# Eight-layer attention and expert kernel on 8 cores: routing matrices made in A0, the keys' wait one step later, other orders of the last products

## The chip, the cores and the metric

The kernel runs on 8 cores of one Trainium2 chip. Each core takes two of the 16 batches and computes all eight layers on them; the cores exchange nothing. The metric is the device time of the slowest core in microseconds (us). A core has TensorE (PE, with its weight loads as PEld), VectorE (DVE), ScalarE (ACT), GpSimd (POOL), and SyncE (SP), which here only issues DMAs. The engines run their own instruction streams and wait for one another on semaphores.

## The reference

`x` is (16, 128, 256) and `ctx` (16, 128, 64), both float32. Four pairs of layers are applied, each to the layer norm of x and added to x:

```
x = x + attention0(ln(x), ctx) @ Wc + bc     # 16 heads of 16, keys and values are ctx itself     A0, wc
x = x + experts0(ln(x))                      # shared 352 wide + 8 experts of 176, 2 of them taken F0
x = x + attention1(ln(x), ctx)               # 32 heads of 8, keys and values are ctx itself      A1
x = x + experts1(ln(x))                      # shared 256 wide + 32 experts of 128, 8 taken       F1
x = x + causal_attention2(ln(x) @ Wq, ctx @ Wkv) @ Wout                                         # A2
x = x + rms_norm(silu(gate) * up) @ w_proj   # gate, up, proj quantised to three levels           F2
x = x + attention3(ln(x), ctx)               # like attention1                                    A3
x = x + experts3(ln(x))                      # shared 352 wide + 8 experts of 176, 2 taken        F3
```

Every expert is computed for every token and weighted with its routing weight (zero where it isn't taken). In F0 and F3 each expert is 176 wide, so the blocks of 128 hidden units don't coincide with experts; a matrix of ones and zeros says which expert a unit belongs to.

## The kernel before, in words

The 256 tokens of a core are two tiles `t` of 128. The hidden units of an expert layer are worked through in blocks `i` of 128 (14 in F0, 34 in F1, 8 in F2, 14 in F3). For a block PE makes gate and up (`gate_up`, L1475 and L1477: x high part times weights high and low part, x low part times weights high part), ACT takes the silu (L795), DVE multiplies it with up (`mul`, L1123, semaphore `mul`), and two or more blocks later PE makes the down product (`down`, L1516 in F1, L1518 in F0 and F3, L1501 and L1502 in F2). The weights come as blocks of a common list: SP loads a block into WS, ACT rounds it to the high part WH (`split_high`, L664), POOL subtracts to get the low part WL (`split_low`, L543: two instructions of 128x256). Blocks 0 to 3 are split in A0, 4 and 5 beside wc, from 6 on in F0.

In F0 and F3 a block from 2 on is multiplied with its tokens' routing weights before the down product: `weights_to_units` (PE, L1492) multiplies the turned weights with SEL8, and DVE multiplies (`weigh`, L1130, semaphore `sw`). SEL8 is the matrix of ones and zeros named above; `whose_units` (POOL, L553 to L561) makes it with memsets and selects in the small tile WHOSE, and one copy of 128x1792. `group_ones` (POOL, L590 and L593) makes GROUP, which PE needs for the quantised weights. The routing itself is a chain of small DVE instructions, `route`, whose third part (L945 to L993) stands in DVE's queue between `mul(0)` and `mul(1)` of F0. The up product of block i needs the bank that `mul(i - 2)` has read.

In F1 the down products of a block go to one of two banks, and DVE adds them to X (`add`, L1155, two instructions, semaphore `y`): `down(i)` waits until `add(i - 2)` is done, and `add` of block i - 3 stood in DVE's queue behind `mul(i)`. After the loop come one more `add` and, for the last two blocks, L1201 by tile. Then the statistics, POOL's root (L479) and the normalising (L887) lead to the next stage. In F0, F2 and F3 the down products of all blocks gather in one bank for each tile, and the last three blocks were made tile by tile (`last_downs`, L1542 and L1543 in F2, L1549 else), so that `finish` can add tile 0 to X (L1226, L1229) after the semaphore `half` while tile 1 is still being made. F2 also needs the root mean square: `squares` (L1525, L1528) sums the squares on PE, DVE scales (L1214), POOL takes the root (L647), and `finish` uses it. There ACT makes the high part AH of the hidden block (L803) and DVE the low part AL (L1136).

An attention is a written order of steps for each of four units n: T (PE turns the queries, L1354), F (scores for the maxima, L1367, DVE takes them, L1086), R (PE turns the queries with their maxima), S (scores, L1376), P (values, L1393), O (turning back, L1428). ACT copies what was turned (L733, L740) and takes the exponentials (L747). `queries(n)` on DVE is L887, L1035 and L1042 in a row; units 0 and 1 are made ahead, unit 2 behind the maxima of unit 0. The keys of A0 are copied by ACT (L676, semaphore `k2`). Steps K, and other calls of `keep_clock` (L1279), are matmuls whose result nobody uses; they fill PE's waits.

## Time and profile before

| | |
|---|---|
| median of 3 runs | 316.68 us (315.62, 316.68, 317.95) |
| profiled execution | 315.59 us |
| its span on the slowest core | 313.9 us (all cores: 313.1 to 313.9) |
| mean granted TensorE clock, every core | 0.995 |
| PE busy | 294.1 us, 94% |
| DVE busy | 203.9 us, 65% |
| ACT busy | 158.9 us, 51% |
| POOL busy | 129.6 us, 41% |
| DMA | 29.76 MB, mean 95 GB/s |

The span is the time from the first to the last instruction of the core; what the device time has above it lies around the program. PE is busy nearly all the time, but its busy time includes the matmuls of `keep_clock`, so it is not all work. The stages lie about as follows in the span: A0 7 to 26 us, F0 33 to 72, A1 74 to 102, F1 107 to 190, A2 196 to 221, F2 227 to 240, A3 244 to 271, F3 276 to 311.

### The profile page before, as it was taken

Reading aid. Unit: us, or ns where it says so; the run is one execution under the profiler, and the core shown is the slowest. Engines: PE = TensorE matmul, PEld = TensorE weight load, DVE = VectorE, ACT = ScalarE, POOL = GpSimd, SP = SyncE. Lnnn points to the kernel's source line nnn. Section 1 sums busy time; section 2 is a strip of 40 time slices with the busy share of each in tenths; the row PEclk is TensorE's granted clock in tenths of the full one; section 3 lists DMA queues with packets and bytes.
Section 4 is the critical chain, followed back from the end, with each engine's and each line's share of the span. In section 5 each row is a group of like instructions: output and inputs, shape, how many; then the busy total and the mean of one; then the engine's idle time right before and its main releaser. Section 6 shows DMA issues by size and latency. Waiting matters only on the chain.

```text
span 313.9 us, 6213 instructions; the slowest of 8 cores (313.1 to 313.9 us)
## 1 busy us (share of the span) xinstructions
PE 294.1 (94%) x2102; PEld 242.1 (77%) x2102; DVE 203.9 (65%) x527; ACT 158.9 (51%) x338; POOL 129.6 (41%) x218
## 2 busy tenths in 40 slices
PE   6798989999999999999999998999999999999996
PEld 4656988886555799999999986777798555699994
DVE  4645765798943476989989876564576865444232
ACT  3694553762686534566664433566274477343410
POOL 5094985892130016877756562050102221003600
PEclk9999999999999899999999999999999999999999
DMA  6564362865031006677778883000000031003200
GB/s 149 186 142 146 103 158 67 219 180 133 0 102 33 1 19 163 177 200 198 191 173 212 200 205 82 2 2 0 0 3 1 2 100 36 0 5 99 69 0 33
DMA packets 21038, 29.76 MB, mean 95 GB/s; under 512 B 2832, under 2 KB 11408, under 8 KB 20880
## 3 DMA queue, kind: packets, MB, share of 16 engines
q1 hardware_dynamic: 21008, 29.37, 36.4%
q8 instruction: 17, 0.28, 0.4%
q14 instruction: 13, 0.11, 0.1%
HBM read 29.10 MB, written 0.26 MB: 94 GB/s over the span
## 4 chain that ended last, share of the span: by engine, by line
PE 78%; DVE 8%; ACT 6%; issue 5%; DMA 1%; POOL 1%; SPq 0%; DVEq 0%; ACTq 0%; POOLq 0%
PE B L1475 18%; PE B L1516 9%; PE B L1477 9%; PE B L1518 5%; PE B L1279 5%; PE B L1393 4%; PE B L1376 4%; PE B L1367 4%; PE B L1354 3%; PE B L1428 2%; PE B L1472 2%; DVE QX L1086 2%; PE B L1335 1%; DMA X<-x 1%; PE B L1492 1%
## 5 line engine op out<-in xcount | busy, mean ns | idle before, releaser
L543 POOL TENSOR_TENSOR WL<-WS,WH 128x256 fp32r<-128x256 f32 x124 | 89.1, 743 | 87.2 <-ACT WH L664 86.5
L1475 PE MATMUL B<-XT,WH 128*128 128x256 f32 x496 | 110.6, 303 | 1.3 <-DVE AV L1123 1.3
L1475 PEld LDWEIGHTS B<-XT,WH 128*128 128x128 f32 x496 | 82.8, 191 | 3.3 <-DVE AV L1123 1.5
L795 ACT ACTIVATE SIL<-B 128x256 f32<-128x256 f32 x70 | 27.0, 385 | 76.6 <-PE B L1475 73.1
L1477 PE MATMUL B<-XT,WL 128*128 128x256 f32 x248 | 65.2, 284 | 0.0
L1123 DVE TENSOR_TENSOR AV<-B,SIL 128x256 f32<-128x256 f32 x70 | 29.4, 422 | 34.6 <-PE B L1475 30.0
L1477 PEld LDWEIGHTS B<-XT,WL 128*128 128x128 f32 x248 | 47.6, 192 | 1.1
L1086 DVE TENSOR_REDUCE QX<-B 128x4 fp32r<-128x512 f32 x48 | 31.5, 688 | 15.1 <-PE B L1367 14.4
L664 ACT CAST WH<-WS 128x512 fp32r<-128x512 f32 x62 | 37.7, 617 | 0.0
L1516 PE MATMUL B<-WD,AV 128*128 128x256 f32 x136 | 34.9, 380 | 0.5 <-DVE X L1155 0.5
L747 ACT ACTIVATE EX<-B 128x512 f32<-128x512 f32 x48 | 29.0, 604 | 12.5 <-PE B L1376 8.3
L1279 PE MATMUL B<-KS_A,IDENTR 128*128 128x512 f32 (+1 forms) x124 | 34.6, 397 | 0.0
L479 POOL TENSOR_TENSOR RS<-VE,HALF 128x1 f32<-128x1 f32 x16 | 9.1, 570 | 51.7 <-DVE VE L883 51.7
L1155 DVE SCALAR_TENSOR_TENSOR X<-B,WGT,X 128x256 f32<-128x256 f32 x60 | 26.0, 474 | 0.1
L1516 PEld LDWEIGHTS B<-WD,AV 128*128 128x128 f32 x136 | 23.2, 189 | 3.0 <-DVE AV L1123 0.9
L1279 PEld LDWEIGHTS B<-KS_A,IDENTR 128*128 128x128 f32 x124 | 21.2, 189 | 4.3 <-issue 1.6
L1354 PE MATMUL B<-IDENT,QX 128*128 128x128 f32 x128 | 19.5, 276 | 3.7 <-ACT KS_A L676 1.9
L1518 PE MATMUL B<-WD,AV 128*128 128x256 f32 x88 | 21.9, 379 | 0.0
L1393 PE MATMUL B<-EX,VU_A 128*32 128x128 f32 x384 | 20.4, 285 | 0.7 <-ACT EX L747 0.7
L1354 PEld LDWEIGHTS B<-IDENT,QX 128*128 128x128 f32 x128 | 14.8, 140 | 7.6 <-ACT KS_A L676 2.4
L1376 PE MATMUL B<-QXT,KS_A 128*128 128x512 f32 x40 | 19.7, 492 | 1.0 <-ACT QXT L740 1.0
L1367 PE MATMUL B<-KS_A,QXT 128*128 128x512 f32 (+1 forms) x48 | 16.6, 398 | 1.6 <-ACT QXT L733 0.6
(191 smaller groups left out, 438.2 us busy)
## 6 DMA issues: line engine op xcount, KB each, us to landing
WS<-wb SPq DMA_DIRECT2D x62, 256.0 KB, 3.6
WD<-wb SPq DMA_DIRECT2D x62, 128.0 KB, 3.9
QA<-qw SPq DMA_DIRECT2D x12, 256.0 KB, 4.9
LW<-lw SPq DMA_DIRECT2D x1, 1072.0 KB, 9.8
X<-x SPq DMA_DIRECT2D x2, 128.0 KB, 3.1
out<-X SPq DMA_DIRECT2D x2, 128.0 KB, 2.0
BC<-bias_c SPq DMA_DIRECT2D x1, 128.0 KB, 9.5
CTX<-ctx SPq DMA_DIRECT2D x1, 64.0 KB, 2.2
```

The lines of the kernel that those rows point to most:

```text
L543: last = nc.gpsimd.tensor_tensor(WL[:, idx % RING, cols], WS[:, idx % RAW, cols], WH[:, idx % RING, cols].bitcast(F32), ALU.subtract)
L664: nc.scalar.copy(WH[:, idx % RING], WS[:, idx % RAW]).then_inc(S.whi, 1)
L1086: nc.vector.tensor_reduce(maxima, of_step, AX, ALU.max).then_inc(S.mx, 1)
L1123: nc.vector.tensor_tensor(AV[:, n % HELD], B[2 + n % 2][:, 0:T], SIL[:, n % 3], ALU.mult).then_inc(S.mul, 1)
L1279: nc.tensor.matmul(bank[:, 0:of.shape[1]], by, of, start=True, stop=True)
L1354: last = nc.tensor.transpose(bank[:, tokens(j)], QX[:, n, tokens(j)].bitcast(F32), IDENT[:])
L1376: last = nc.tensor.matmul(B[2 + s % 2][:], KS1[a.keys][:, n, tokens(s)], QXT2[:, n % 2], start=True, stop=True)
L1393: last = nc.tensor.matmul(B[6 + n % 2][bass.ts(j, STRIP), tokens(s)], values_of, EX[:, (q0 + s) % 4, tokens(j)], start=True, stop=True, sk ...
L1475: last = nc.tensor.matmul(bank[:, 0:T], WH[:, k, at], x, start=first, stop=final)
L1477: nc.tensor.matmul(bank[:, 0:T], WL[:, k, at], x, start=False, stop=False)
L1516: last = nc.tensor.matmul(B[4 + n % 2][:, bass.ts(t, D)], hidden, WD[:, idx % RING], start=True, stop=True)
L1518: last = nc.tensor.matmul(B[6 + t][:, 0:D], hidden, WD[:, idx % RING], start=i == 0, stop=i == f.n - 1)
```

## The change

Six edits. (1) POOL makes SEL8 and GROUP in A0, behind a wait for the second unit's queries, instead of between the weight splits that precede F0. (2) PE waits for keys and values behind the first step T of an attention, not ahead of it. (3) In the last block of F1 the `add` of an earlier block stands ahead of `mul`. (4) In F2 DVE instead of ACT makes AH of the last block. (5) `last_downs` goes by block in F3; in F0 one down product of tile 1 is put ahead of the last of tile 0, in F2 two. (6) In F2 DVE's wait for the AH/AL buffer stands first in `low`.

```diff
--- before.py
+++ after.py
@@ -610,6 +610,9 @@
             for t in range(NT):
                 root(0, t)
             values("A0")
+            pool.wait_ge(S.qlo, 2)
+            whose_units()
+            group_ones()
             for idx in range(SPLIT_IN_A0):
                 split_low(idx)
             routers_low()
@@ -624,9 +627,7 @@
                 root(1, t)
             pool.wait_ge(S.ln_xn, xn_at("F0") + NT)
             split_low(SPLIT_IN_A0)
-            group_ones()
             split_low(SPLIT_IN_A0 + 1)
-            whose_units()
             for idx in range(SPLIT_IN_WC, RING):
                 split_low(idx)
             experts(F0)
@@ -799,8 +800,9 @@
                     act.wait_ge(S.mul, n + 1)
                     ge(act, S.sg, i - 2)
                     nc.scalar.activation(SQ_SUM[:] if i == 0 else SQ[:, i % 2], AV[:, n % HELD], ACT.Square).then_inc(S.sq, 1)
-                    ge(act, S.dn, n - 2)
-                    nc.scalar.copy(AH[:, n % 3], AV[:, n % HELD]).then_inc(S.ah, 1)
+                    if i < f.n - 1:
+                        ge(act, S.dn, n - 2)
+                        nc.scalar.copy(AH[:, n % 3], AV[:, n % HELD]).then_inc(S.ah, 1)
 
                 def token_weights():
                     turned = 1 if f is F0 else 2
@@ -1131,8 +1133,11 @@
 
                 def low(i):
                     n = f.step + i
+                    ge(dve, S.dn, n - 2)
+                    if i == f.n - 1:
+                        dve.wait_ge(S.mul, n + 1)
+                        nc.vector.tensor_copy(AH[:, n % 3], AV[:, n % HELD]).then_inc(S.ah, 1)
                     dve.wait_ge(S.ah, i + 1)
-                    ge(dve, S.dn, n - 2)
                     nc.vector.tensor_tensor(AL[:, n % 3], AV[:, n % HELD], AH[:, n % 3].bitcast(F32), ALU.subtract).then_inc(S.al, 1)
 
                 def gather(i):
@@ -1169,6 +1174,8 @@
                     late = [b for b in BETWEEN[i] if b < i] if weighed(f) else []
                     for b in late:
                         weigh(b)
+                    if f is F1 and i == f.n - 1:
+                        add(i - LAG - 1)
                     mul(i)
                     if weighed(f):
                         for b in BETWEEN[i] + AFTER[i]:
@@ -1183,7 +1190,7 @@
                     if f is F1:
                         if i < 4:
                             route(i + 2)
-                        if i >= LAG + 1:
+                        if LAG + 1 <= i < f.n - 1:
                             add(i - LAG - 1)
                     if f is F0 and i == KEYS1_AT - 1:
                         keys("A1")
@@ -1394,9 +1401,10 @@
                                                 start=True, stop=True, skip_group_check=True)
                     last.then_inc(S.pv, 1)
 
-                pe.wait_ge(S.k2, a.keys == "A1" and 2 or 1)
-                pe.wait_ge(S.vu, {"A0": 1, "A1": 2, "A2": 3}[a.keys])
-                for stage, n, s in ORDER[a.name]:
+                for k, (stage, n, s) in enumerate(ORDER[a.name]):
+                    if k == 1:
+                        pe.wait_ge(S.k2, a.keys == "A1" and 2 or 1)
+                        pe.wait_ge(S.vu, {"A0": 1, "A1": 2, "A2": 3}[a.keys])
                     if stage == "T":
                         pe.wait_ge(S.qlo, a.unit + n + 1)
                         pe.wait_ge(S.qhi, a.unit + n + 1)
@@ -1530,27 +1538,40 @@
 
                 def last_downs():
 
-                    for t in range(NT):
+                    if f is F3:
                         for i in range(f.n - 1 - LAG, f.n):
-                            n = f.step + i
-                            if f is F2:
-                                if t == 0:
-                                    if i == f.n - 1:
-                                        squares()
-                                    pe.wait_ge(S.al, i + 1)
-                                w, res = WQ[:, bass.ds(N_GU + i * D, D)], B[6 + t][:, 0:D]
-                                nc.tensor.matmul(res, AH[:, n % 3, tokens(t)], w, start=False, stop=False)
-                                last = nc.tensor.matmul(res, AL[:, n % 3, tokens(t)], w, start=False, stop=i == f.n - 1)
-                            else:
-                                idx = f.w + i
-                                if t == 0:
-                                    pe.wait_ge(S.sw, routed_at(f, i) + 1)
-                                    pe.wait_ge(DSEM[idx % RING], 16 * (idx // RING + 1))
-                                last = nc.tensor.matmul(B[6 + t][:, 0:D], AV[:, n % HELD, tokens(t)], WD[:, idx % RING],
+                            idx = f.w + i
+                            pe.wait_ge(S.sw, routed_at(f, i) + 1)
+                            pe.wait_ge(DSEM[idx % RING], 16 * (idx // RING + 1))
+                            for t in range(NT):
+                                last = nc.tensor.matmul(B[6 + t][:, 0:D], AV[:, (f.step + i) % HELD, tokens(t)], WD[:, idx % RING],
                                                         start=False, stop=i == f.n - 1)
-                            if t:
-                                last.then_inc(S.dn, 1)
-                        if t == 0:
+                                if t == 0 and i == f.n - 1:
+                                    last.then_inc(S.half, 1)
+                            last.then_inc(S.dn, 1)
+                        return
+                    one, two, three = range(f.n - 1 - LAG, f.n)
+                    fill = [(1, one), (1, two)] if f is F2 else [(1, one)]
+                    for t, i in [(0, one), (0, two)] + fill + [(0, three)] + [(1, two), (1, three)][len(fill) - 1:]:
+                        n = f.step + i
+                        if f is F2:
+                            if t == 0:
+                                if i == three:
+                                    squares()
+                                pe.wait_ge(S.al, i + 1)
+                            w, res = WQ[:, bass.ds(N_GU + i * D, D)], B[6 + t][:, 0:D]
+                            nc.tensor.matmul(res, AH[:, n % 3, tokens(t)], w, start=False, stop=False)
+                            last = nc.tensor.matmul(res, AL[:, n % 3, tokens(t)], w, start=False, stop=i == three)
+                        else:
+                            idx = f.w + i
+                            if t == 0:
+                                pe.wait_ge(S.sw, routed_at(f, i) + 1)
+                                pe.wait_ge(DSEM[idx % RING], 16 * (idx // RING + 1))
+                            last = nc.tensor.matmul(B[6 + t][:, 0:D], AV[:, n % HELD, tokens(t)], WD[:, idx % RING],
+                                                    start=False, stop=i == three)
+                        if t:
+                            last.then_inc(S.dn, 1)
+                        elif i == three:
                             last.then_inc(S.half, 1)
 
                 if f is F2:
```

Where the instructions stand now. First POOL, from A0 to the start of F0, where `L553` to `L561` are `whose_units`, `L590` and `L593` `group_ones`, and `L543` the weight splits (lines of the new kernel with +, of before with -):

```order
 L490 MEMSET VU_A 128x8
 L491 COPY VU_A<-CTX 128x8x16
-L543 TENSOR_TENSOR WL<-WS,WH 128x256 x8
-L549 TENSOR_TENSOR RW<-LW,RW 128x96
-L619 TENSOR_TENSOR X<-X,BC 128x256 x2
-L482 MEMSET KS_A 128x2048
...
-L543 TENSOR_TENSOR WL<-WS,WH 128x256 x2
-L590 MEMSET GROUP 128x128
-L593 MEMSET GROUP 64x64 x2
-L543 TENSOR_TENSOR WL<-WS,WH 128x256 x2
 L553 MEMSET WHOSE 128x112
```

The two makers are gone from between the splits; the splits of F0's blocks 4 to 9 now stand in one row behind the roots of the layer norm, and `L561 CAST SEL<-WHOSE 128x1792` stands ahead of the first split of A0.

Second DVE at the end of F1 (`AV<-B,SIL` is `mul`, `X<-B,WGT,X` are the adds), before:

```order
L1123 TENSOR_TENSOR AV<-B,SIL 128x256
L1155 SCALAR_TENSOR_TENSOR X<-B,WGT,X 128x256 x2
L1123 TENSOR_TENSOR AV<-B,SIL 128x256
L1155 SCALAR_TENSOR_TENSOR X<-B,WGT,X 128x256 x4
L1201 SCALAR_TENSOR_TENSOR X<-B,WGT,X 128x256 x2
L879 BN_STATS ST<-X 128x6
```

and now:

```order
L1125 TENSOR_TENSOR AV<-B,SIL 128x256
L1160 SCALAR_TENSOR_TENSOR X<-B,WGT,X 128x256 x4
L1125 TENSOR_TENSOR AV<-B,SIL 128x256
L1160 SCALAR_TENSOR_TENSOR X<-B,WGT,X 128x256 x2
L1208 SCALAR_TENSOR_TENSOR X<-B,WGT,X 128x256 x2
L881 BN_STATS ST<-X 128x6
```

One block's add has moved ahead of the last `mul`.

Third PE at the end of F2 (`B<-WQ,AH` and `B<-WQ,AL` are the two halves of a down product, `B<-ONES,...` are the squares), before:

```order
L1542 MATMUL B<-WQ,AH 128x256
L1543 MATMUL B<-WQ,AL 128x256
L1542 MATMUL B<-WQ,AH 128x256
L1543 MATMUL B<-WQ,AL 128x256
L1525 MATMUL B<-ONES,SQ_SUM 128x2 x2
L1528 MATMUL B<-ONES,SQ 128x2 x2
L1542 MATMUL B<-WQ,AH 128x256
L1543 MATMUL B<-WQ,AL 128x256
```

and now:

```order
L1563 MATMUL B<-WQ,AH 128x256
L1564 MATMUL B<-WQ,AL 128x256
L1563 MATMUL B<-WQ,AH 128x256
L1564 MATMUL B<-WQ,AL 128x256
L1563 MATMUL B<-WQ,AH 128x256
L1564 MATMUL B<-WQ,AL 128x256
L1563 MATMUL B<-WQ,AH 128x256
L1564 MATMUL B<-WQ,AL 128x256
L1533 MATMUL B<-ONES,SQ_SUM 128x2 x2
L1536 MATMUL B<-ONES,SQ 128x2 x2
L1563 MATMUL B<-WQ,AH 128x256
```

Two down products of tile 1 now stand ahead of the squares.

## Rows read from the trace of the kernel before

**Rows 1.** The page: busy time of the engines, and the chain's shares.

```profile
PE 294.1 (94%) x2102; PEld 242.1 (77%) x2102; DVE 203.9 (65%) x527; ACT 158.9 (51%) x338; POOL 129.6 (41%) x218
PE 78%; DVE 8%; ACT 6%; issue 5%; DMA 1%; POOL 1%; SPq 0%; DVEq 0%; ACTq 0%; POOLq 0%
```

**Rows 2.** The chain of waits, start of A0: start us, length us, what.

```profile
7.82 0.59 ACT KS_A L676
8.45 0.67 PE B L1354 x4
```

**Rows 3.** Timeline of DVE, A0: start us, length us, instruction, idle before.

```profile
3.86 0.21 DVE L899 CAST KU<-CTX 128x128 fp32r<-128x128 f32 x1
...
8.07 0.29 DVE L1042 TENSOR_TENSOR QX<-XN,QX 128x128 fp32r<-128x128 f32 x1
...
11.53 0.34 DVE L887 TENSOR_SCALAR XN<-X,MV,RS 128x128 f32<-128x128 f32 x1
```

**Rows 4.** Timeline of PE, A0.

```profile
13.58 1.04 PE L1354 MATMUL B<-IDENT,QX 128*128 128x128 f32 x8
```

**Rows 5.** Timeline of ACT, A0.

```profile
15.46 0.60 ACT L740 CAST QXT<-B 128x512 fp32r<-128x512 f32 x1
```

**Rows 6.** Timeline of POOL, A0 and start of F0.

```profile
15.65 5.67 POOL L543 TENSOR_TENSOR WL<-WS,WH 128x256 fp32r<-128x256 f32 x8 [7.98 <-ACT WH L664]
...
34.79 0.20 POOL L553 MEMSET WHOSE<- 128x112 f32 x1
...
36.89 1.68 POOL L561 CAST SEL<-WHOSE 128x1792 fp32r<-128x1792 f32 x1
```

**Rows 7.** Timeline of DVE, F0.

```profile
36.96 1.64 DVE L985 TENSOR_TENSOR R<-R,R 128x16 f32<-128x16 f32 x1
38.63 0.66 DVE L992 CAST WTS<-R 128x16 fp32r<-128x16 f32 x1
...
39.90 0.74 DVE L1123 TENSOR_TENSOR AV<-B,SIL 128x256 f32<-128x256 f32 x2
...
56.23 0.76 DVE L899 CAST KU<-CTX 128x128 fp32r<-128x128 f32 x1
```

**Rows 8.** Timeline of PE, F0.

```profile
40.36 0.39 PE L1475 MATMUL B<-XT,WH 128*128 128x256 f32 x1 [1.26 <-DVE AV L1123]
```

**Rows 9.** The chain of waits, end of F0.

```profile
70.27 1.13 DVE WQ L1068
```

**Rows 10.** Timeline of PE, end of F1.

```profile
188.32 2.08 PE L1516 MATMUL B<-WD,AV 128*128 128x256 f32 x8 [0.52 <-DVE X L1155]
```

**Rows 11.** Timeline of DVE, end of F1.

```profile
186.97 0.43 DVE L1123 TENSOR_TENSOR AV<-B,SIL 128x256 f32<-128x256 f32 x1 [1.08 <-PE B L1475]
187.31 1.85 DVE L1155 SCALAR_TENSOR_TENSOR X<-B,WGT,X 128x256 f32<-128x256 f32 x4
```

**Rows 12.** The chain of waits, end of F2.

```profile
238.28 0.44 PE B L1525 x4
...
240.22 3.74 PE B L1279 x16
```

**Rows 13.** Timeline of DVE, end of F2 and start of A3.

```profile
242.82 0.29 DVE L1042 TENSOR_TENSOR QX<-XN,QX 128x128 fp32r<-128x128 f32 x1
...
245.61 2.64 DVE L1086 TENSOR_REDUCE QX<-B 128x4 fp32r<-128x512 f32 x4 [0.39 <-PE B L1367]
```

**Rows 14.** Timeline of PE, end of F3.

```profile
308.94 1.99 PE L1549 MATMUL B<-WD,AV 128*128 128x256 f32 x8
```

**Rows 15.** Timeline of SP's queue, end of the program.

```profile
310.13 1.64 SPq L447 DMA_DIRECT2D out<-X  x2
```

**Rows 16.** Timeline of PE, start of F1.

```profile
106.10 0.25 PE L1320 MATMUL B<-RW,XT 128*128 128x32 f32 x1 [0.56 <-ACT XT L697]
```

**Rows 17.** Windows of 1 us: length, busy (count) of PE, PEld, DVE, ACT, POOL; clock, DMA.

```profile
107.00:108.00 1.00, 1.00 (x6) 1.00 (x7) 0.75 (x2) 0.98 (x2) 0.00 (x0) 0.50 0.00 0
...
111.00:112.00 1.00, 1.00 (x11) 1.00 (x10) 0.54 (x3) 0.08 (x1) 0.00 (x0) 1.00 0.00 0
```

## The prediction, made before the changed kernel ran

> **What bounds the kernel now.** I read the page first: PE is busy 94% of the span and holds 78% of the chain of waits [rows 1]. So an edit gains only where PE, on that chain, waits for another engine, or where the chain has left PE. I then followed the chain through the five places that the edits touch, and at each read the timelines of the engines beside it.
>
> At the start of A0 the chain runs through ACT: its second copy of keys ends at 8.41, PE starts the first turn at 8.45, and ACT copies the turned queries when that has ended, at 9.12 [rows 2]. In F0 PE waits 1.26 us for a `mul` [rows 8]. At the end of F1 it waits 0.52 us for an add [rows 10]. At the end of F2 and at the start of A3 it runs through 16 matmuls of `keep_clock` [rows 12]. At the end of F3 the last 8 pieces of down products start anew behind a wait for a product of DVE [rows 14]. Elsewhere the edits touch nothing that the chain holds.
>
> **F0, the makers moved.** In F0 the copy that makes SEL8 ran on POOL from 36.89 to 38.57 [rows 6]. DVE's routing step L985, an instruction on 16 columns, began at 36.96 and lasted 1.64 us, to 38.60: it ended with the copy. L992 behind it lasted 0.66 beside a weight split, and L993 about the same [rows 7]. So `mul(1)` came at 39.90 and PE, which had asked at 40.36 - 1.26 = 39.10, stood still [rows 7, 8]. Without the copy POOL is not idle: the splits of blocks 6 and 7 take its place. Eight of them take 5.67 us in A0 [rows 6], 0.71 each; ACT delivers block 6 at about 36.0, so four splits fill 36.0 to 38.8. If each of L985, L992 and L993 waits for the end of one split, as L992 did, L993 ends at about 38.8 and `mul(1)` begins near 38.8, 1.1 us earlier. PE then waits 0.1 to 0.2 instead of 1.26. **Term: -1.1 us.** From both sides: -1.26 if DVE slips between the splits, -0.5 if each of the three waits 0.2 us more than one split. I take -1.1, the value of L992's own row. What is late next in F0 are waits of 0.2 to 0.3 us for weighed blocks, which move with PE.
>
> **A0, the makers added and the first turn moved.** The first turn needs only the queries of unit 0, which DVE makes ahead of those of unit 1 (finished at 8.07 + 0.29 [rows 3]), so PE can be through with it by about 8.4, and ACT can copy its result right behind the keys at 8.41 instead of 9.12: the start of A0 comes 0.7 us earlier [rows 2]. Against this stands POOL: it now starts the makers at 8.4, when the second unit's queries are done. The copy began 36.89 - 34.79 = 2.1 us behind the first memset [rows 6], so it runs from 10.5 to 12.2. POOL itself has room, since it was idle 7.98 us until 15.65 [rows 6]; the splits stay where they are. But DVE makes the third unit's queries, three instructions from SBUF to SBUF, at 11.53 [rows 3], and with the earlier start at 10.8, inside the copy. A copy of DVE of the same size, L899, took 0.21 us alone [rows 3] and 0.76 beside a split [rows 7]. So I let the queries wait until 12.2: 0.67 later than before. The maxima of unit 1 and the turn R that needs them slide as much. Before, R's turn ended at 13.58 + 1.04 = 14.62 and ACT took it at 15.46, 0.84 later [rows 4, 5], because ACT had other work; 0.67 of that slack is used up, and about 0.15 of the 0.7 us reaches the rest of A0. **Term: -0.15 us**, with -0.7 as one end (the queries are not held) and +0.4 as the other (all POOL instructions to 12.8 hold DVE: 12.8 - 11.53 = 1.27, less the slack of 0.84).
>
> The rule that speaks against this move is in the Trainium skill, page "SBUF — State Buffer", section "SBUF: two separate sides": VectorE and GpSimd share one pair of ports, it is held for a whole instruction, and the other engine stands still. The trace agrees for L985 and L899; by it the A0 term is the -0.15 taken above, and by a mere sharing of bandwidth it would be nearer to -0.5.
>
> **End of F0: 0.** One down product fills PE's short wait for the last weighed block, but DVE's queue is what holds tile 0: L1068 runs from 70.27 to 71.40 [rows 9], and the add to X comes behind it. PE fills the rest with `keep_clock`.
>
> **End of F1.** DVE was idle 1.08 us ahead of the last `mul` at 186.97 [rows 11]; the moved add takes half of the 1.85 us that four of its instructions take, 0.9, and fits, since its product is a block (2.3 us) old. PE's wait of 0.52 [rows 10] goes. The next add then is bound by its down product, which ends at 188.32 - 0.52 = 187.80, instead of by the queue (187.31 + 0.9 = 188.2): 0.4 earlier, and with it the last down product, L1201 and all behind it. **Term: -0.4 us**; ends -0.5 and 0 (if the moved add is late and holds the last `mul`).
>
> **End of F2.** The two down products that are now ahead of the squares are four matmuls of 0.12, so the squares at 238.28 come 0.47 later, and with them the root and the add to X. DVE's extra copy (0.3) is needed only behind the squares and costs nothing. But 240.22 + 3.74 = 243.96 is when PE ends its 16 idle matmuls [rows 12]; the first queries were ready at 243.11 [rows 13] and will be at 243.58. The next place is the first maxima at 245.61, where DVE had 0.39 of slack [rows 13]: 0.47 - 0.39 = 0.08. **Term: +0.05 us**, ends 0 and +0.47. The table load that ACT now begins 0.4 earlier is off the path.
>
> **End of F3.** By block, the last product is needed only behind four others, and PE no longer stands still. Eight pieces with a restart take 1.99 us from 308.94 [rows 14]; twelve without one would end at 310.57 instead of 310.95. Tile 0 leaves at about 310.6 instead of 310.13 [rows 15], close to tile 1 at 311.0, and the two stores may overlap. **Term: -0.3 us**, ends -0.4 and 0.
>
> A1, A2 and A3 had keys and values long before their first turn: 0. The other order of two waits in F2: 0, since both are met.
>
> **Sum:** -1.1 - 0.15 - 0.4 + 0.05 - 0.3 = -1.9 us. The profiled execution took 315.59 with a span of 313.9, so the same execution would take 313.7 with a span of 312.0. It lies 1.1 below the median of the runs, 316.68. Against the median I get **314.8 us**. Its own range, from the terms' ends taken half together, is 314.1 to 315.7.
>
> **The rivals.**
>
> *The clock's low stretch goes (15%).* At the start of F1 the granted clock stood at 0.50, the lower level of 1.2 GHz, from about 106.9 to 110.1, while PE was working: 6 matmuls in a microsecond against 11 at full clock [rows 17]. PE had paused 0.56 us just before [rows 16]. In those 3.2 us it did some 15 matmuls at 0.21 that take 0.12 otherwise: 1.5 us. The edits put this place 1.3 us earlier, and if the clock then doesn't fall, the gain is 1.9 + 1.5 = 3.4: 313.3. For it: it is a single fall in 314 us, at a pause that is no longer than others. Against it: all 8 cores show it, and nothing ahead of F1 shortens the pause.
>
> *The clock falls in more places (18% together).* The same mechanism the other way: entries to F0 and F3 have pauses like that of F1. One more stretch of 1.5 gives -0.4, 316.3 (13%); two of them, at F0 and at F3, give +1.1, **317.8, slower than before** (5%). It decides from the second stretch on, since 1.9 covers one. For it: the three runs lie 1.1 and 1.3 apart, about a stretch each. Against it: PE now pauses less, not more, at each place.
>
> *POOL's splits hold DVE as the copy did (11%).* If L985 to L993 lose most of what the copy gave back, F0 brings 0.4 to 0.5, and the sum is -1.2: 315.5. For it speaks that L992 and L899 both took over 0.6 us beside splits; against it, that neither took longer than one.
>
> *The queries of A0 aren't held (9%).* Then A0 gives -0.7, the sum is -2.5: 314.2.
>
> That the edits don't do what they say I rule out for the orders; the moved waits could turn out idle, which is the last rival's opposite and lies in the range.
>
> **The numbers.** The forecast has 47%. The range that leaves out no more than 2 in 10 runs from 313.0 (the clock's stretch gone) to 316.6 (one more stretch); only the case of two, and scatter of the runs, lie outside. About 1%, 3.2 us, is what a measurement of this kernel tells from no change. Faster by more: 0.15 from the first rival and 0.02 from the others, 0.17. Slower by more: 0.02, from two stretches and more. Within: 0.81.
>
> **What would show it.** F0: L985 to L993 under 0.8 us each, `mul(1)` about 1.1 us nearer to the first matmul of F0, PE's wait there under 0.3. A0: ACT's copy of the first turn right behind the keys; L887 of unit 2 long, or late by the length of the copy; the exponentials behind it not 0.7 but some 0.15 earlier. F1: no PE wait for L1160, the last adds 0.4 nearer to the last gate. F2: squares 0.47 later against the gates, first turn of A3 straight behind `keep_clock`. F3: twelve pieces in a row. The forecast is wrong if the granted clock shows other stretches at 0.5, or if DVE in A0 holds the second unit so long that ACT runs empty.

## The result and the profile after

The changed kernel takes **313.31 us** (median of 4 runs, 313.09 to 313.64) against 316.48 (4 runs, 315.62 to 317.95): a ratio of 0.989 with a 95% interval of 0.9875 to 0.9913. Two further comparisons gave 0.988 (0.985 to 0.992) and 0.990 (0.988 to 0.991). The difference is 3.2 us, just at the bound of 1% that the prediction drew. Forecast were 314.8 in a range of 313.0 to 316.6: the range holds the result, near its lower end, and the forecast is 1.5 us too high. Some executions fall in a slower state of the chip; ratios and intervals leave them out, medians of runs do not.

The page's busy line and chain shares, and the first, second and sixth line of the view of cores (span, mean granted clock):

```profile
PE 295.1 (95%) x2102; PEld 243.3 (78%) x2102; DVE 203.3 (65%) x528; ACT 158.6 (51%) x337; POOL 129.7 (42%) x218
...
PE 75%; DVE 9%; ACT 6%; issue 4%; DMA 2%; POOL 2%; SPq 0%; DVEq 0%; ACTq 0%; POOLq 0%
```

```profile
core 0: 311.7 us, clock 0.994
core 1: 310.4 us, clock 1.000
...
core 5: 311.9 us, clock 0.994
```

Against [rows 1] the work is the same (one instruction went from ACT to DVE), and the span is 2.0 us shorter on the slowest core. In the profile before, all eight cores stood at 0.995. Now three stand at 1.000, so totals can't be compared core by core, but stages can: DVE's statistics of a layer norm (BATCH_NORM_STATS2, 16 of them) stand at the same places in every kernel, and the time from one to another is a stage. The table is worked out so, from the starts in DVE's timeline. The last stage runs to the end of the span. "Fall" is a stretch at 0.50 of the granted clock.

| stage | before | after | step predicted | measured |
|---|---|---|---|---|
| A0 | 22.25 | 22.42 | -0.15 | +0.17 |
| F0, no fall | 43.7 | 42.6 | -1.1 | -1.1 |
| A1 | 31.32 | 31.18 | 0 | -0.15 |
| F1, one fall | 87.93 | 87.47 | -0.4 | -0.45 |
| A2 | 29.13 | 28.97 | 0 | -0.16 |
| F2 and A3 | 41.85 | 41.80 | +0.05 | -0.05 |
| F3 and end | 41.5 | 40.95 | -0.3 | -0.55 |
| sum | | | -1.9 | -2.3 |

The values up to A2 repeat on the cores within 0.05, but for F0 on core 5 (ACT waits 0.4 us for a DMA, which makes it 43.02) and where the clock falls (F0 is 43.64 on cores 2 and 4). F2 with A3 scatters more than it moved (41.83 to 41.96 before, 41.78 to 41.94 after), and so does the last stage (41.34 to 41.53 before, 40.90 to 41.31 after); more on that below.

**F0.** DVE's timeline, slowest core (start us, length us, instruction, idle before):

```profile
37.22 0.26 DVE L987 TENSOR_TENSOR R<-R,R 128x16 f32<-128x16 f32 x1
37.51 0.65 DVE L994 CAST WTS<-R 128x16 fp32r<-128x16 f32 x1
38.20 0.67 DVE L995 TENSOR_TENSOR WTS<-R,WTS 128x16 fp32r<-128x16 f32 x1
38.78 0.74 DVE L1125 TENSOR_TENSOR AV<-B,SIL 128x256 f32<-128x256 f32 x2
```

and PE's:

```profile
39.25 0.39 PE L1483 MATMUL B<-XT,WH 128*128 128x256 f32 x1 [0.24 <-DVE AV L1125]
```

The step that lasted 1.64 us [rows 7] lasts 0.26, the next two are beside splits and stay at 0.65, and PE's wait of 1.26 [rows 8] is 0.24.

**A0.** Timelines of POOL, DVE, ACT and PE in this order:

```profile
10.31 1.68 POOL L561 CAST SEL<-WHOSE 128x1792 fp32r<-128x1792 f32 x1
```

```profile
10.96 1.25 DVE L889 TENSOR_SCALAR XN<-X,MV,RS 128x128 f32<-128x128 f32 x1
11.98 0.33 DVE L1037 TENSOR_SCALAR QX<-X,MV,RS 128x128 fp32r<-128x128 f32 x1
```

```profile
12.24 0.30 ACT L710 CAST QX<-XN 128x128 fp32r<-128x128 f32 x1 [1.23 <-DVE XN L889]
12.45 0.58 ACT L741 CAST QXT<-B 128x512 fp32r<-128x512 f32 x1
```

```profile
13.08 0.51 PE L1383 MATMUL B<-QXT,KS_A 128*128 128x512 f32 x1 [0.71 <-ACT QXT L741]
```

The SEL8 copy holds DVE's XN of unit 2, as foreseen: the next instruction of DVE starts at 11.98, when the copy ends (10.31 + 1.68 = 11.99). But ACT's copy of these queries (L710) waits for that XN, and stands in ACT's queue ahead of the copy of the first turn R (L741), which the first scores S need. That is one turn R sooner than the place where the prediction counted its slack [rows 5].

**F1 and F3.** DVE and PE at the end of F1, PE and SP's queue at the end of F3:

```profile
184.14 1.85 DVE L1160 SCALAR_TENSOR_TENSOR X<-B,WGT,X 128x256 f32<-128x256 f32 x4
186.09 0.42 DVE L1125 TENSOR_TENSOR AV<-B,SIL 128x256 f32<-128x256 f32 x1
```

```profile
185.89 1.89 PE L1524 MATMUL B<-WD,AV 128*128 128x256 f32 x8
187.98 1.10 PE L1524 MATMUL B<-WD,AV 128*128 128x256 f32 x4 [0.20 <-DVE X L1160]
```

```profile
306.40 2.75 PE L1547 MATMUL B<-WD,AV 128*128 128x256 f32 x12
```

```profile
309.21 0.82 SPq L447 DMA_DIRECT2D out<-X  x2
```

PE's wait of 0.52 ahead of eight matmuls [rows 10] is gone; 0.20 is left ahead of the last four. At the end twelve pieces run in a row, and the two stores are issued within 0.82 us, not 1.64 [rows 15]. The second issue ends at 310.03, that is 39.07 us behind the start of the stage; before, it ended at 311.77, 39.40 us behind it. So 0.33 us is gained up to there.

### The profile page after: what moved, and what is told of

It reads as the page before. It is cut to its first block, busy times and chain, and to the rows that moved or that the text cites. A ratio compares the mean times of both kernels' runs of the same rounds, so it can differ in the third digit from the quotient of the medians.

```text
span 311.9 us, 6213 instructions; the slowest of 8 cores (309.6 to 311.9 us)
## 1 busy us (share of the span) xinstructions
PE 295.1 (95%) x2102; PEld 243.3 (78%) x2102; DVE 203.3 (65%) x528; ACT 158.6 (51%) x337; POOL 129.7 (42%) x218
## 4 chain that ended last, share of the span: by engine, by line
PE 75%; DVE 9%; ACT 6%; issue 4%; DMA 2%; POOL 2%; SPq 0%; DVEq 0%; ACTq 0%; POOLq 0%
PE B L1483 16%; PE B L1524 9%; PE B L1485 8%; PE B L1286 7%; PE B L1400 4%; PE B L1383 4%; PE B L1526 4%; PE B L1374 4%; PE B L1361 3%; PE B L1436 2%; PE B L1480 2%; DMA QA<-qw 2%; DVE QX L1088 2%; PE B L1342 1%; ACT EX L748 1%
## 5 line engine op out<-in xcount | busy, mean ns | idle before, releaser
L543 POOL TENSOR_TENSOR WL<-WS,WH 128x256 fp32r<-128x256 f32 x124 | 89.1, 743 | 85.0 <-ACT WH L665 84.5
```

Source lines behind the costliest of these rows:

```text
L543: last = nc.gpsimd.tensor_tensor(WL[:, idx % RING, cols], WS[:, idx % RAW, cols], WH[:, idx % RING, cols].bitcast(F32), ALU.subtract)
```

## The experiments

**First, the parts by themselves**, each with the time of all and the stages that differ. All four ran on one chip. The kernel before took 317.03 there.

**Makers alone.** The kernel before with

```diff
             values("A0")
+            pool.wait_ge(S.qlo, 2)
+            whose_units()
+            group_ones()
```

and the two calls in F0 gone.

> The kernel before with the first edit alone: the routing matrices (SEL8, WHOSE and their helpers) are made on POOL in A0; the first turn still waits for the keys. My theory: F0 becomes shorter by 1.1 us, as in the change, with L987 to L995 of DVE under 0.8 us each. In A0 the SEL8 copy runs from about 10.5 to 12.2 and the queries of unit 2 (due at 11.53) are held by it for about 0.65 us, and through the ACT instruction that reads them A0 becomes 0.3 to 0.7 us longer. Rival one: the slack at ACT's copy of R(1) covers it, A0 changes by 0. Rival two: F0's gain belongs to the order of the first turn and not to the makers, F0 changes by 0. Both theories: A1, A2, A3, F1, F2, F3 unchanged. Sum by my theory: -0.6 us, less or more by 1.5 for each stretch of the clock at 0.5 that goes or comes.

Measured: 314.68 us, ratio 0.992 (0.989 to 0.996). F0 42.6: -1.1 on every core without a fall in it, so its gain belongs to this edit alone. A0 22.28 to 22.32: **+0.03**, where I had +0.3 to +0.7. The number is that of rival one, but the slack that covers the delay lies at ACT's copy of the first R, not of the second. Timelines of DVE and ACT, core 0:

```profile
11.04 0.88 DVE L888 TENSOR_SCALAR XN<-X,MV,RS 128x128 f32<-128x128 f32 x1
```

```profile
11.96 0.30 ACT L710 CAST QX<-XN 128x128 fp32r<-128x128 f32 x1 [0.86 <-DVE XN L888]
12.16 0.58 ACT L741 CAST QXT<-B 128x512 fp32r<-128x512 f32 x1
```

Without the early turn DVE comes to the copy later, is held for 0.5 us only, and L741 starts at 12.16; in the kernel before it started at 12.13 on this core, bound by PE's turn.

**First turn alone.** The kernel before with

```diff
-                pe.wait_ge(S.k2, ...)
-                pe.wait_ge(S.vu, ...)
-                for stage, n, s in ORDER[a.name]:
+                for k, (stage, n, s) in enumerate(ORDER[a.name]):
+                    if k == 1:
+                        pe.wait_ge(S.k2, ...)
+                        pe.wait_ge(S.vu, ...)
```

> The kernel before with the second edit alone: PE waits for keys and values behind the first turn of a stage instead of ahead of it. My theory: A0 becomes 0.5 to 0.7 us shorter, since nothing holds the queries of unit 2 without the makers. A1 and A2 become 0.15 us shorter each, because two waits that are long met no longer stand ahead of the first turn (0.26 behind its queries becomes 0.06); A3, where keep_clock holds the first turn, changes by 0. Rival: the 0.15 us of A1 and A2 in the change came from the other order of the down products ahead of them; then A1 and A2 change by 0 here. A second rival for A0: the early start is lost in the queue of ACT also without the makers, and A0 changes by 0. Sum by my theory: -0.9 us, less or more by 1.5 for each stretch of the clock at 0.5 that goes or comes.

Measured: 315.73 us, ratio 0.9955 (0.992 to 0.9985). A0 21.62 to 21.65 on five cores (-0.6), 21.79 to 22.17 on the three whose queries came later against the keys. A1 31.18, A2 28.97: -0.15 and -0.16, so these belong to this edit; A3 and F0 as before. In ACT's timeline of core 0 the first turn follows the keys at once, and in DVE's nothing holds the XN of unit 2:

```profile
7.88 0.59 ACT L733 CAST QXT<-B 128x512 fp32r<-128x512 f32 x1
```

```profile
10.27 0.34 DVE L887 TENSOR_SCALAR XN<-X,MV,RS 128x128 f32<-128x128 f32 x1
```

**Orders alone.** The changed kernel with the first two edits undone.

> The changed kernel with the first two edits undone, that is the new orders of the last products of F0, F1, F2 and F3 alone. My theory: F1 becomes 0.45 us shorter, F3 with the end 0.55 us shorter, the part of F2 that ends with the squares 0.45 longer and A3 0.45 shorter, F0 and A0 unchanged, A1 and A2 unchanged. Rival: the 0.15 us that A1 and A2 gained in the change came from this order; then both are 0.15 shorter here. A second one for F3: its gain came from a higher clock at the end and is 0.2 here. Sum by my theory: -1.0 us, less or more by 1.5 for each stretch of the clock at 0.5 that goes or comes.

Measured: 316.08 us, ratio 0.995 (0.992 to 0.999). F1 -0.45, F2 +0.43, A3 -0.4; A0, A1 and A2 unchanged, so the first rival falls. The end takes 40.86 to 40.98 us on seven cores. That is 0.55 less than in the profile of the kernel before, but only about 0.3 less than on this chip with the old order: makers alone and turn alone have 41.2 to 41.5 where the clock doesn't fall. The second rival's 0.2 falls by the rows: up to the end of the second store's issue 0.35 us is gained, with the clock at 1.00 in both.

**All together.**

> The changed kernel again, unaltered, beside the three parts on one chip. By stages it should be the sum of the three parts, -2.3 us on a core whose clock falls as often as in the kernel before: A0 0 to +0.2, F0 -1.1, A1 and A2 -0.15 each, F1 -0.45, F3 -0.55. If parts help or hurt each other, it is in A0: the sum of the parts alone there would be -0.3 to +0.2. A rival: the 3.2 us between the medians belong to the edits by more than 2.3, then it shows on cores with equal clock too. My theory for the rest: stretches of the clock at 0.5 that some cores had in the kernel before and not in this one.

Measured: 313.62 us, ratio 0.988 (0.985 to 0.992), stages as in the table. Makers +0.03 and turn -0.6 make together +0.17 in A0. That is an interaction worth 0.75 us, since with the early turn DVE and ACT run into the copy. Everywhere else the parts add up within 0.1.

**Which queue carries the delay.** In the changed kernel ACT's copy of the queries of unit 2 goes behind its copy of the first R:

```diff
-                        if n + 1 < UNITS:
+                        if n + 1 < UNITS and not (a.index == 0 and n == 1):
```

and `query_high(a, xbase, 2)` behind that copy.

> The changed kernel, with ACT's copy of the queries of unit 2 (which waits for the XN that DVE makes beside the SEL8 copy of POOL) behind ACT's copy of the first turn R of A0 instead of ahead of it. My theory (the delay reaches A0 through ACT's queue): PE's first S of A0 starts at once behind its turn, 1.1 us of wait become about 0.35, and A0 becomes 0.3 to 0.6 us shorter than the 22.42 us of the change; what is left of the delay then comes through the queries themselves, in the turn R of unit 1 that needs them. Rival: DVE's queue carries the delay (the maxima and the queries of unit 2 behind the long XN), then A0 stays within 0.1 of 22.42 although PE's first wait becomes shorter. F0 and all else unchanged by both.

Measured: A0 21.83 to 21.85 on all cores, **-0.57**. (The total, 321.47 beside 321.87 for the kernel before, comes from a chip whose clock stands lower in F1; only stages are read here.) ACT's timeline, and DVE's, core 0:

```profile
11.61 0.59 ACT L741 CAST QXT<-B 128x512 fp32r<-128x512 f32 x1 [1.03 <-PE B L1362]
12.18 0.30 ACT L710 CAST QX<-XN 128x128 fp32r<-128x128 f32 x1
```

```profile
10.53 1.62 DVE L890 TENSOR_SCALAR XN<-X,MV,RS 128x128 f32<-128x128 f32 x1
```

DVE is held as long as before, and the stage is still 0.57 shorter: ACT's queue carried the delay. DVE's own share is what is left against 21.65, 0.2 us. It shows in PE's timeline as a wait for the maxima ahead of the second R:

```profile
13.84 0.66 PE L1362 MATMUL B<-IDENT,QX 128*128 128x128 f32 x4 [0.54 <-DVE QX L1089]
```

**Why A1 and A2 gained.** My theory was a price for each wait. The kernel before with

```diff
+                if a.index == 1:
+                    pe.wait_ge(S.kt, 1)
+                    pe.wait_ge(S.kx, 1)
```

> The kernel before, with two more waits on PE, met long before, ahead of the first turn of A1 alone. My theory (each wait that stands ahead of a matmul costs the queue about 0.1 us behind the last semaphore, met or not): A1 becomes 0.15 to 0.2 us longer (31.3 to 31.5), its first turn starts about 0.45 us behind its queries instead of 0.26; A2, A0 and the rest unchanged. Rival: met waits cost nothing, and the 0.15 us that A1 and A2 gained came from what the waits do not touch: A1 stays at 31.3. A second rival: they are worked off while PE waits for the late semaphore; then A1 stays as well, and the order of the waits is what counts.

Measured: A1 31.32, as before. **The theory fell.** The program as built shows what the source hides. There each of these matmuls carries one wait itself, and the others are instructions of their own ahead of it. For A1 of the kernel before, the late wait (`qlo`) comes first, then an instruction with `qhi` and `vu`, then the matmul with `k2`. With the two waits gone, only `qhi` stands ahead and the matmul carries `qlo`. So I wrote the four waits in the other order:

```diff
-                pe.wait_ge(S.k2, ...)
-                pe.wait_ge(S.vu, ...)
                 for stage, n, s in ORDER[a.name]:
                     if stage == "T":
                         pe.wait_ge(S.qlo, a.unit + n + 1)
                         pe.wait_ge(S.qhi, a.unit + n + 1)
+                        if n == 0:
+                            pe.wait_ge(S.k2, ...)
+                            pe.wait_ge(S.vu, ...)
```

> The kernel before with all four waits still ahead of the first turn of a stage, but written in another order: the wait for the late low halves of the queries (qlo) is now the one that the matmul itself carries, and the three that are long met stand ahead of it. In the kernel before one more wait instruction and the matmul stood behind the wait for qlo. My new theory: what costs is not how many waits stand ahead, but what stands behind the late one. Then A1 and A2 become 0.15 us shorter each (31.17 and 28.97), as where the two waits were moved away, and PE's start is 0.06 us behind DVE's query instead of 0.27; A0, where the keys come last, changes by 0. Rival: the number of waits counts (four against two); then A1 and A2 stay at 31.32 and 29.13.

Measured: A1 31.18, A2 28.97, the whole gain with all four waits in place. Here are DVE's last instruction of the queries and PE's first turn, core 0: first the kernel before, then the one with two more waits, the one with the other order, and the changed kernel.

```profile
73.53 0.29 DVE L1042 TENSOR_TENSOR QX<-XN,QX 128x128 fp32r<-128x128 f32 x1
```

```profile
74.08 0.63 PE L1354 MATMUL B<-IDENT,QX 128*128 128x128 f32 x4 [0.28 <-DVE QX L1042]
```

```profile
73.31 0.29 DVE L1042 TENSOR_TENSOR QX<-XN,QX 128x128 fp32r<-128x128 f32 x1
```

```profile
73.86 0.63 PE L1354 MATMUL B<-IDENT,QX 128*128 128x128 f32 x4 [0.27 <-DVE QX L1042]
```

```profile
73.76 0.29 DVE L1042 TENSOR_TENSOR QX<-XN,QX 128x128 fp32r<-128x128 f32 x1
```

```profile
74.10 0.66 PE L1354 MATMUL B<-IDENT,QX 128*128 128x128 f32 x4
```

```profile
73.18 0.29 DVE L1044 TENSOR_TENSOR QX<-XN,QX 128x128 fp32r<-128x128 f32 x1
```

```profile
73.53 0.66 PE L1361 MATMUL B<-IDENT,QX 128*128 128x128 f32 x4 [0.51 <-DVE QX L1044]
```

Take the start of PE less the end of DVE: 74.08 - 73.82 = 0.26, 73.86 - 73.60 = 0.26, 74.10 - 74.05 = 0.05, 73.53 - 73.47 = 0.06. The step of 0.2 us comes with instructions behind the late wait, not with their number ahead of it.

A2 refines this. There the matmul carries a wait for the mask in all versions. In the kernel before, `qlo` stands in the first of two wait instructions; in the other order it stands in the second, directly ahead of the matmul. DVE's last instruction of the queries and PE's first turn in A2, core 0, of the kernel before and of the one with the other order:

```profile
195.76 0.29 DVE L1042 TENSOR_TENSOR QX<-AO,QX 128x128 fp32r<-128x128 f32 x1
```

```profile
196.31 0.63 PE L1354 MATMUL B<-IDENT,QX 128*128 128x128 f32 x4 [0.22 <-DVE QX L1042]
```

```profile
194.33 0.29 DVE L1042 TENSOR_TENSOR QX<-AO,QX 128x128 fp32r<-128x128 f32 x1
```

```profile
194.73 0.63 PE L1354 MATMUL B<-IDENT,QX 128*128 128x128 f32 x4
```

PE starts 196.31 - 196.05 = 0.26 behind DVE in the first and 194.73 - 194.62 = 0.11 in the second, though the matmul doesn't carry `qlo` there either. So the delay was 0.26 with a wait instruction and the matmul behind the late wait, 0.11 with the matmul alone behind it, and 0.05 where the matmul carried it.

My expectation for A0 missed: it became 22.55, **+0.3**, where I had 0. There the keys (`k2`) are late, the matmul had carried their wait, and now a wait instruction and the matmul stand behind it: PE starts 0.25 us behind ACT's last copy of keys instead of 0.04 (core 0). That is the same rule from its other side.

**The copy out of the way.** Two versions of the changed kernel let the SEL8 copy run at another time. In both it is split off from `whose_units` as `spread_units`. The first makes the small parts ahead of the roots, so that the copy can come earlier:

```diff
+            whose_units()
             for t in range(NT):
                 root(0, t)
             values("A0")
             pool.wait_ge(S.qlo, 2)
-            whose_units()
+            spread_units()
```

> The changed kernel, with the small parts of the routing matrices (memsets and selects) made on POOL ahead of the roots, so that behind the second unit's queries only the SEL8 copy is left: it runs from about 8.2 to 9.9, while DVE waits for the first turn's product, instead of 10.4 to 12.0. My theory: DVE's XN of unit 2 takes 0.34 us again, A0 is as in the kernel with the first turn alone (21.6 us, 0.8 less than in the change), F0 keeps its 1.1: the sum is -3.1 us on a core whose clock falls as often as in the kernel before, 312.8 to 313.0 as a median, the fastest of all. Rivals: the copy holds DVE's maxima (reads of PSUM) at 9.45, and half of the gain is lost; or the small parts make the first roots later, then A0 starts later by as much (up to 1.5 us) and nothing is won; or the first turn's gain of 0.6 shows only on cores whose first queries come late, then A0 is 22.2.

Measured: 320.51 us against 321.87 for the kernel before, ratio 0.995 (0.991 to 0.999), on the chip of the ACT experiment. A0 is 21.64 to 21.99 on seven cores, and 22.42 on core 1. POOL's and DVE's timelines, core 7:

```profile
5.61 0.55 POOL L479 TENSOR_TENSOR RS<-VE,HALF 128x1 f32<-128x1 f32 x1
...
8.25 1.69 POOL L563 CAST SEL<-WHOSE 128x1792 fp32r<-128x1792 f32 x1 [1.05 <-DVE QX L1047]
```

```profile
10.50 0.34 DVE L892 TENSOR_SCALAR XN<-X,MV,RS 128x128 f32<-128x128 f32 x1
```

The XN is free, but POOL comes to the roots at 5.6 only. On core 1 the second tile's statistics began at 4.71, earlier than on any other core, and A0 counts from there: what this core gained at the start it waited for POOL's roots. A part of the second rival holds, then, and the forecast of 312.8 to 313.0 can't be judged on that chip.

The second version lets the copy wait for the third unit's queries:

```diff
             pool.wait_ge(S.qlo, 2)
             whose_units()
             group_ones()
+            pool.wait_ge(S.qlo, 3)
+            spread_units()
```

> The changed kernel, with the SEL8 copy alone held back on POOL until the third unit's queries of A0 are made: it then runs from about 11.3 to 13.0, beside DVE's maxima, which read PSUM, and ends near the start of the XN of unit 3, for which ACT has 0.8 us of slack. My theory: the XN of unit 2 takes 0.34 us, that of unit 3 at most 1.0, ACT's queue is never held, and A0 is 21.6 to 21.9 us on every core (0.6 to 0.8 less than in the change, without the late roots of the version that made the small parts early), all else as in the change. Against the changed kernel on the same chip -0.7 us. Rivals: the copy holds the maxima too, A0 22.2; or it makes the weight splits of blocks 0 and on late, and the down products of F0 with them: then F0 is longer by what A0 gains.

> The changed kernel, unaltered, beside the version with the later SEL8 copy on one chip: by stages A0 22.42, F0 42.62, A1 31.18, A2 28.97. Expected 0.7 us above that version, by the theory that A0 alone differs; equal to it by the rival that A0's gain is given back in F0.

Measured on one chip: **312.77 us** (312.66 to 312.96) against 313.32 (313.23 to 313.51) for the changed kernel and 316.58 before; ratios 0.988 (0.9866 to 0.9895) and 0.990 (0.988 to 0.991). No run of one reaches the other. A0 is 21.64 to 21.72 on seven cores and 22.10 on core 0, F0 stays at 42.6 where the clock doesn't fall in it. The gain is 0.55 us where I had 0.7. Timelines of POOL and DVE, core 0:

```profile
11.55 1.68 POOL L564 CAST SEL<-WHOSE 128x1792 fp32r<-128x1792 f32 x1 [1.16 <-DVE QX L1049]
```

```profile
10.50 0.34 DVE L894 TENSOR_SCALAR XN<-X,MV,RS 128x128 f32<-128x128 f32 x1
...
11.34 1.31 DVE L1093 TENSOR_REDUCE QX<-B 128x4 fp32r<-128x512 f32 x2
12.56 0.75 DVE L894 TENSOR_SCALAR XN<-X,MV,RS 128x128 f32<-128x128 f32 x1
13.23 0.33 DVE L1042 TENSOR_SCALAR QX<-X,MV,RS 128x128 fp32r<-128x128 f32 x1
```

The maxima, which read PSUM, take 1.31 us beside the copy and 1.29 without it. Only the XN of unit 3 is held, to the copy's end at 13.23, where ACT has room. This is the fastest version that ran.

## Why the prediction was right, and where it missed

- **F0, -1.1:** held in size, where the clock doesn't fall in F0. What it rested on (each step as long as one split) is what L994 and L995 show; L987 took 0.26 and not a split's length, but began 0.26 later than its forerunner in the kernel before, so the end came out as forecast. On a core whose clock falls in F0 almost nothing of the gain is left: 43.64 in the changed kernel, 43.73 with the first turn alone.
- **A0, -0.15:** the step "about 0.15 of the 0.7 us reaches the rest of A0" failed, and its sign is wrong: +0.17. That the XN would be held until 12.2 was right (11.98). What failed is where the slack was read: at the copy of the second R, at 15.46 [rows 5], and not along ACT's queue, where the query copy that waits for DVE stands ahead of the copy of the first R. The experiment on ACT's order shows it.
- **A1 and A2, 0 each:** failed, -0.15 each. "Keys and values long before" is true, but a wait that is met still had a price by its place. Shown by the two experiments on the waits.
- **End of F1, -0.4:** held (-0.45). **End of F2, +0.05:** the mechanism held (F2 +0.43, A3 -0.48), the sum is -0.05.
- **End of F3, -0.3:** the stage shows -0.55, but the term was about right. Up to the end of the second store's issue the gain is 0.33 (39.40 to 39.07), near the 0.38 that PE's rows gave (310.95 against 310.57). The rest lies between that issue and the end of the span. There the kernel before has 2.1 us in its profile on seven cores, but makers alone, with the same order of stores, has 1.8 on core 2, and the changed kernel has 1.8 to 2.2. So some 0.2 of the table's -0.55, and of its sum of -2.3, is scatter between executions and not shown to be the edit's.
- **Why the median moved by 3.2 and not by 2.3.** For the profiled execution the forecast was 313.7 with a span of 312.0; it took 313.64 with a span of 311.9. (That they agree so closely is in part luck, as core 5 lost 0.4 to a DMA.) What missed is the step from there to the median: I added the same 1.1 us as in the kernel before, while the four runs of the changed kernel lie between 313.09 and 313.64. I had treated the fall of the clock as one event, alike on all cores. It comes on each core by itself, on none, one or two places, and the time is that of the slowest of eight. Over the timed runs whose cores are on record, by mean granted clock of each core (for the kernel before these are the runs of the two later comparisons):

| kernel | 1.000 | about 0.995 | 0.992 or less | slowest core, mean |
|---|---|---|---|---|
| before, 13 runs | 11 cores, 311.9 us | 47, 313.2 | 46, 314.6 | 315.1 |
| changed, 11 runs | 31 cores, 309.8 us | 49, 311.3 | 8, 311.5 | 311.7 |

(The times are medians of the cores' spans.) At an equal clock the kernel is 2.1 and 1.9 us faster, which fits the table's 2.3 less the scatter of 0.2; the slowest core is 3.4 faster, since before it mostly had a second fall. So about two thirds of the gain are the edits' steps, and the rest comes from falls that became rarer. The first rival's 313.3 was met in its number, and in its mechanism only in part: in the profiled run three cores have no fall and two have theirs at F0 instead, but the slowest two still have it at F1. The second rival's further falls, at F0 and F3, do occur on single cores of the changed kernel and of the parts alone. With each edit alone fewer cores stand in the last column (makers 5 of 32, turn 10 of 32, orders 6 of 32, against 46 of 104). With four runs each that may in part be chance, for the turn above all, and why it should be so stays open.

## What to carry to other kernels

When a step is delayed, follow the *queue* of each engine that waits for it: the first instruction that stands behind the waiting one sets the slack, not the first that needs the data. When an operation is moved to a "free" engine, place it beside work of the neighbour that it doesn't hold up (here the maxima, which read PSUM), and test it together with the edits that shift that neighbour. Of several waits ahead of an instruction, the one that is met last should be the one it carries itself, or else the last one ahead of it.

## What the runs showed of the hardware

- **POOL and DVE.** Beside the 1.68 us copy of 128x1792 a TENSOR_SCALAR from SBUF to SBUF, 0.34 us alone, took 0.75 to 1.62, and the next instruction of DVE started when the copy ended; two maxima over PSUM took 1.31 against 1.29. The Trainium skill, page "SBUF — State Buffer", section "SBUF: two separate sides", says that the lock concerns operations of VectorE in a two-port mode, or with two inputs in SBUF while GpSimd reads SBUF, and that it lasts the whole instruction. The trace agrees in that the XN is held to the copy's end and the maxima are not; in which mode the XN runs, no trace shows.
- **Waits on PE.** The start of the first turn behind DVE's last instruction: 0.26, 0.11 or 0.05 us, by what stands behind the late wait, above.
- **A fall costs what stands beside it.** At the start of F1 it costs 1.5 us (87.47 against 85.98), and as much at the start of F3 (42.74 against 41.26, makers alone, cores 3 and 1). At the start of F0 it costs 1.0 in the changed kernel (core 2, 43.64 against 42.61) and nothing where PE still waits for DVE there as in the kernel before (first turn alone, core 0, 43.73). The last holds on nine of twelve cores with the makers in F0 and a fall there; on the other three F0 is 44.35 to 44.43, and why is open. In A0 it costs 0.7 (23.12 against 22.40, the changed kernel's second profile, cores 7 and 1), and behind the last matmul nothing (40.94 on core 3 of the changed kernel, 40.90 on core 7 without it). Windows of 1 us (length, busy and count of PE, PEld, DVE, ACT, POOL; clock, DMA) of the changed kernel on core 2 and on core 1:

```profile
34.00:35.00 1.00, 1.00 (x6) 1.00 (x6) 0.36 (x4) 0.99 (x2) 0.00 (x0) 0.50 0.88 283
```

```profile
34.00:35.00 1.00, 1.00 (x11) 1.00 (x10) 0.63 (x5) 0.97 (x2) 0.62 (x1) 1.00 0.65 182
```

and of the kernel with the first turn alone, core 0:

```profile
34.00:35.00 1.00, 1.00 (x7) 1.00 (x6) 0.27 (x2) 0.80 (x2) 0.79 (x4) 0.50 0.48 77
```

PE is busy all through in each, with 6, 11 and 7 matmuls. In the last of them F0 is no longer for it; the wait for DVE that follows, which is 1.26 us without a fall [rows 8], is the likely place where the lost time is made good.
